# Graph layer on eight cores: the last 32 rows of the streamed panels spread over all partitions, a row ring counted in bytes, and one store for each output pair

## Chip, cores and metric

One Trainium2 chip, all eight NeuronCores. Each core runs the same program on its own eighth of the result; nothing is sent between cores. The metric is device microseconds of the slowest core.

## The reference

A graph convolution over a dense 8192 x 8192 matrix, a residual and a layer norm, all in float32:

```python
deg = adj.sum(axis=1)                       # row sums, 8192
dis = (deg + 1e-8) ** (-0.5)
a_norm = dis[:, None] * adj * dis[None, :]
h = a_norm @ x                              # x: 8192 x 256
y = x + h @ W.T + b                         # W: 256 x 256
out = (y - mean(y)) / sqrt(var(y) + 1e-5)   # over the 256 columns
```

Each core needs its own part of adj for the product, and the whole rows of all others for their degrees.

## The kernel before

A core owns 1024 rows of the result, eight panels of 128. For every row of the other 7168 (56 far panels of 128 rows, FAR) it needs the degree, and for that it streams the whole rows: `rows[j]`, 128 x 8192, as two chunks of 4096 columns (2 MB each) into `row_ring`, which has four slots. 112 such loads are the bulk of the 278 MB that a core reads. The last panel comes in five chunks of 4096, 2048, 1024, 768 and 256 columns. Chunks are numbered through: 108 and 109 are those of panel 54, 110 to 114 those of panel 55, the last. SP issues all of them; a chunk may be issued when the one that held its slot has been summed by both readers.

Each chunk is summed by two engines: ACT (L309) takes the left half, with an activation that accumulates, DVE (L369) the right half. When a panel's chunks are summed, DVE adds the parts to the degree (L375), POOL raises it to -1/2 (L252), and ACT multiplies the panel's 128 rows of x with it (L319). The parts of adj that multiply x (128 x 1024 for each far panel) come with x in loads of four panels, which ACT issues into `col_ring`. PE multiplies them for 53 panels (MAIN) into four PSUM banks (L443), and the own panels in between, whose degrees come from column sums that POOL adds up.

The last three panels (TAIL) take another way round: their x is multiplied with W first (`tail_y`, at the start, L453), so that behind the 53rd panel PE can turn the sum so far to the output's shape (L481, from `h_t`), add the residual with an identity product (L486), and then add each tail panel as eight products, one for each own panel t, of 128 rows by 128 columns with 256 columns of `tail_y` (L493). Panels 53 and 54 are scaled by ACT, the last one by DVE (L400). The eight outputs lie in eight different PSUM banks. As soon as output t is complete, DVE (t even: L405, L407) or ACT (t odd: L341) makes its variance; in three batches (t 0 to 3, 4 and 5, 6 and 7) DVE forms var_eps (L414), POOL its power (L283), and ACT (L346) and DVE (L422) normalise into `res`. SP stores pairs of outputs, 256 KB each (L229): after the first batch two of them, after the others one each.

On DVE the last panel's degree and scaling stand ahead of all statistics; on POOL its power stands ahead of the three powers of the norm; on PE each tail panel's eight products wait for that panel's scaling.

Of the kernel before, what the change touches and what calls it, by code (L numbers as in the profile page):

```python
# [25 lines left out]
F32 = mybir.dt.float32  # L26
# [4 lines left out]
P = 128  # L31
N = 8192
# [15 lines left out]
LAST_WIDTHS = (CHUNK, CHUNK // 2, CHUNK // 4, 3 * CHUNK // 16, CHUNK // 16)  # L48
SLOTS = 4
# [12 lines left out]
ACT_NORMS = ((2, 3), (5,), (7,))  # L62
DVE_NORMS = ((0, 2), (4, 5), (6, 7))
PAIR = 2


def chunks_of(j):

    widths = LAST_WIDTHS if j == FAR - 1 else (CHUNK,) * CHUNKS
    starts = [sum(widths[:c]) for c in range(len(widths))]  # L70
    return [(j * CHUNKS + c, start // CHUNK, slice(start % CHUNK, start % CHUNK + width))
            for c, (start, width) in enumerate(zip(starts, widths))]
# [7 lines left out]
def chunks_until(j):  # L80

    return chunks_of(j)[-1][0] + 1


def build_program():
# [5 lines left out]
    tail_xt = nc.dram_tensor("tail_xt", [P, TAIL, HALVES, P], F32, kind="ExternalInput").ap()  # L91
    w_t = nc.dram_tensor("w_t", [P, HALVES, D], F32, kind="ExternalInput").ap()
# [4 lines left out]
    with ctx:  # L97
# [6 lines left out]
        row_ring = sb("row_ring", [P, SLOTS, CHUNK])  # L104
# [10 lines left out]
        tail_y = sb("tail_y", [P, TAIL, D])  # L115
        sums = sb("sums", [P, FAR, 1 + 2 * len(LAST_WIDTHS)])
        deg = sb("deg", [P, OWN + FAR])
        dis = sb("dis", [P, OWN + FAR])
# [18 lines left out]
        xw_ps = ps[:, H_BANKS:H_BANKS + TAIL, 0:D]  # L137
        deg_ps = ps[:, BANKS - 1, 0:OWN]
        bias_ps = ps[:, BANKS - 1, 0:D]
# [9 lines left out]
        rows_in = [sem(f"rows_in{s}") for s in range(SLOTS)]  # L149
# [15 lines left out]
        bias_ready = sem("bias_ready")  # L165
        xw_done = sem("xw_done")
# [23 lines left out]
        CONSTS_IN, CONSTS_MADE = 16 * 3, 7  # L190
# [12 lines left out]
        def rows_landed(n):  # L203

            return rows_in[n % SLOTS], 16 * (n // SLOTS + 1)

# [7 lines left out]
        def _(sp):  # L214
# [3 lines left out]
            for j in range(FAR):  # L218
                for n, half, columns in chunks_of(j):
                    if n >= SLOTS:  # L220
                        sp.wait_ge(act_summed, n - SLOTS + 1)
                        sp.wait_ge(dve_summed, n - SLOTS + 1)  # L222
                    sp.dma_start(row_ring[:, n % SLOTS, 0:columns.stop - columns.start], rows[j, :, half * CHUNK + columns.start:half * CHUNK + columns.stop])\  # L223
                        .then_inc(rows_in[n % SLOTS], 16)
# [306 lines left out]
```

## Time and profile before

| | |
|---|---|
| time, median of 2 runs | 827.33 us (827.3 to 827.37) |
| the profiled execution | 827.62 us |
| its span on the slowest core (core 2) | 826.1 us |
| spans of the eight cores | 822.1 to 826.1 us |
| PE / DVE / ACT / POOL busy | 44% / 34% / 31% / 23% of the span |
| read from HBM, mean rate | 277.09 MB, 337 GB/s |

No engine is busy for half of the span, so the chain of waits and the timeline of the last 25 us say more than the busy shares. Times in rows are microseconds from the start of the core's span. A PE product of float32 shows as two MATMUL instructions (two passes), each with a weight load of its own (PEld). Engines with a q behind the name (SPq, ACTq) are the sequencers that issue transfers.

### The profile page before, as it was taken

Reading aid. Unit: us, or ns where it says so; the run is one execution under the profiler, and the core shown is the slowest. Engines: PE = TensorE matmul, PEld = TensorE weight load, DVE = VectorE, ACT = ScalarE, POOL = GpSimd, SP = SyncE. Lnnn points to the kernel's source line nnn. Section 1 sums busy time; section 2 is a strip of 40 time slices with the busy share of each in tenths; the row PEclk is TensorE's granted clock in tenths of the full one; section 3 lists DMA queues with packets and bytes.
Section 4 is the critical chain, followed back from the end, with each engine's and each line's share of the span. In section 5 each row is a group of like instructions: output and inputs, shape, how many; then the busy total and the mean of one; then the engine's idle time right before and its main releaser. Section 6 shows DMA issues by size and latency. Waiting matters only on the chain.

```text
span 826.1 us, 3054 instructions; the slowest of 8 cores (822.1 to 826.1 us)
## 1 busy us (share of the span) xinstructions
PE 359.5 (44%) x614; PEld 154.8 (19%) x614; DVE 281.6 (34%) x196; ACT 256.2 (31%) x307; POOL 193.7 (23%) x137
## 2 busy tenths in 40 slices
PE   0205252533444443525334534335253445269885
PEld 0102120211111111212111211112121112134354
DVE  0243432332333324324323233243243242343344
ACT  0122332332333324324323233233243232353344
POOL 0893211121211212211212112122112121340001
PEclk9857667675766786766767576756766567769989
DMA  9999999999999999999999999999999999999993
GB/s 275 342 346 340 342 341 345 344 346 344 345 342 344 349 346 345 345 345 342 346 346 349 347 343 343 346 348 344 349 346 349 346 342 342 347 347 348 345 329 107
DMA packets 19750, 278.35 MB, mean 337 GB/s; under 512 B 2193, under 2 KB 2322, under 8 KB 3346
## 3 DMA queue, kind: packets, MB, share of 16 engines
q1 hardware_dynamic: 17424, 241.18, 84.8%
q10 hardware_dynamic: 2306, 36.96, 13.0%
q14 instruction: 15, 0.12, 0.1%
q8 instruction: 5, 0.08, 0.0%
HBM read 277.09 MB, written 1.05 MB: 337 GB/s over the span
## 4 chain that ended last, share of the span: by engine, by line
DMA 90%; DVE 8%; issue 1%; PE 0%; SPq 0%; ACT 0%; DVEq 0%; POOLq 0%; POOL 0%; ACTq 0%
DMA row_ring<-rows 90%; DVE sums L369 8%; PE ps L493 0%; DVE stats L405 0%; SPq L217 0%; ACT row_ring L309 0%; POOLq L97 0%; DVEq L368 0%; POOL dis L252 0%; ACT squares L341 0%; SPq L222 0%; ACT res L346 0%; SPq L223 0%; DVE mean_var L407 0%; DVE tail_y L400 0%
## 5 line engine op out<-in xcount | busy, mean ns | idle before, releaser
L443 PE MATMUL ps<-col_ring 128*128 128x512 f32 x424 | 303.6, 883 | 428.0 <-ACT col_ring L319 428.0
L369 DVE TENSOR_REDUCE sums<-row_ring 128x1 f32<-128x2048 f32 (+2 forms) x115 | 256.4, 2230 | 500.1 <-DMA row_ring<-rows 500.1
L309 ACT ACTIVATE row_ring<-row_ring 128x2048 f32<-128x2048 f32 (+2 forms) x115 | 214.5, 1865 | 522.0 <-DMA row_ring<-rows 521.8
L443 PEld LDWEIGHTS ps<-col_ring 128*128 128x128 f32 x424 | 118.8, 295 | 611.5 <-issue 611.5
L252 POOL TENSOR_TENSOR dis<-deg,minus_half 128x1 f32<-128x1 f32 x56 | 32.7, 584 | 598.1 <-DVE deg L375 598.1
L248 POOL TENSOR_TENSOR col_sum<-col_sum,col_ring 128x1024 f32<-128x1024 f32 x56 | 131.0, 2338 | 1.0
L443 PE MATMUL ps<-own 128*128 128x512 f32 x64 | 27.6, 592 | 0.0
L319 ACT ACTIVATE col_ring<-col_ring,dis 128x256 f32<-128x256 f32 x53 | 26.1, 493 | 2.3 <-POOL dis L252 2.3
L309 ACT ACTIVATION_READ_ACCUMULATOR row_ring<-row_ring 128x1 f32 x115 | 21.4, 187 | 0.0
L453 PE MATMUL ps<-wt_sb,xt_sb 128*128 128x256 f32 x12 | 4.8, 583 | 27.0 <-DVE wt_sb L358 27.0
L443 PEld LDWEIGHTS ps<-own 128*128 128x128 f32 x64 | 12.2, 190 | 15.3 <-issue 15.3
L261 POOL TENSOR_TENSOR col_sum<-col_sum,own 128x1024 f32<-128x1024 f32 x6 | 14.6, 2432 | 0.9
L309 ACT ACT_TABLE_LOAD x1 | 1.3, 1283 | 36.5 <-DMA row_ring<-rows 36.5
L493 PE MATMUL ps<-tail_y,col_ring 128*128 128x256 f32 x48 | 11.0, 382 | 3.1 <-ACT tail_y L319 2.1
L375 DVE TENSOR_REDUCE deg<-sums 128x1 f32<-128x5 f32 (+1 forms) x56 | 8.8, 158 | 5.9 <-ACT row_ring L309 0.3
L493 PEld LDWEIGHTS ps<-tail_y,col_ring 128*128 128x128 f32 x48 | 9.0, 190 | 5.0 <-issue 3.8
L354 DVE TENSOR_REDUCE wt_mean<-wt_sb 128x2 f32<-128x512 f32 x1 | 0.7, 686 | 24.2 <-DMA xt_sb<-tail_xt 24.2
L453 PEld LDWEIGHTS ps<-wt_sb,xt_sb 128*128 128x128 f32 x12 | 3.6, 312 | 27.8 <-issue 27.0
L481 PE MATMUL ps<-wt_sb,h_t 128*128 128x256 f32 x32 | 7.1, 381 | 1.8 <-DVE h_t L383 1.8
L257 POOL TENSOR_TENSOR col_sum<-own 128x1024 f32<-128x1024 f32 x1 | 2.3, 2341 | 21.6 <-DMA own<-own_colx 21.6
L481 PEld LDWEIGHTS ps<-wt_sb,h_t 128*128 128x128 f32 x32 | 6.0, 190 | 3.3 <-issue 2.6
L264 POOL TENSOR_TENSOR res<-own,bias_sb 128x2048 f32<-128x2048 f32 x1 | 4.5, 4489 | 0.0
(41 smaller groups left out, 47.8 us busy)
## 6 DMA issues: line engine op xcount, KB each, us to landing
row_ring<-rows SPq DMA_DIRECT2D x111, 2048.0 KB, 24.5
col_ring<-far_colx ACTq DMA_DIRECT2D x13, 2560.0 KB, 18.5
own<-own_colx SPq DMA_DIRECT2D x2, 2560.0 KB, 17.1
col_ring<-far_colx ACTq DMA_DIRECT2D x1, 2176.0 KB, 17.8
row_ring<-rows SPq DMA_DIRECT2D x1, 1024.0 KB, 17.9
out<-res SPq DMA_DIRECT2D x4, 256.0 KB, 2.7
row_ring<-rows SPq DMA_DIRECT2D x1, 512.0 KB, 13.0
xt_sb<-tail_xt ACTq DMA_DIRECT2D x1, 384.0 KB
```

Of the source, the lines that this page charges most:

```text
L248: pool.tensor_tensor(col_sum[:, :], col_sum[:, :], col(j), ALU.add).then_inc(col_sum_done, 1)
L252: pool.tensor_tensor(dis[:, OWN + j:OWN + j + 1], deg[:, OWN + j:OWN + j + 1], minus_half[:, 0:1], ALU.pow).then_inc(dis_done, 1)
L261: pool.tensor_tensor(col_sum[:, :], col_sum[:, :], own[:, t, 0:OWN_ROWS], ALU.add)\
L264: pool.tensor_tensor(res[:, :, :], own[:, :, OWN_ROWS:COLX], bias_sb[:, None, :].to_broadcast([P, OWN, D]), ALU.add).then_inc(residual_don ...
L309: act.activation(part, part, ACT.Copy, accum_out=sums[:, j, 1 + 2 * c:2 + 2 * c])\
L319: act.activation(scaled, scaled, ACT.Copy, scale=dis[:, OWN + j:OWN + j + 1]).then_inc(x_scaled, 1)
L369: dve.tensor_reduce(sums[:, j, 2 + 2 * c:3 + 2 * c], row_ring[:, n % SLOTS, width // 2:width], AX_X, ALU.add).then_inc(dve_summed, 1)
L375: dve.tensor_reduce(deg[:, OWN + j:OWN + j + 1], sums[:, j, 0:1 + 2 * len(chunks_of(j))], AX_X, ALU.add).then_inc(deg_done, 1)
L443: ins = pe.matmul(h_ps(h, i), x[:, h * P:(h + 1) * P], columns[:, i * BANK:(i + 1) * BANK], start=first, stop=last)
L453: ins = pe.matmul(xw_ps[:, k, :], xt_sb[:, k, h, :], wt_sb[:, h, :], start=h == 0, stop=h == HALVES - 1)
L481: pe.matmul(out_ps[t], h_t[:, h, t * P:(t + 1) * P], wt_sb[:, h, :], start=h == 0, stop=False)
L493: ins = pe.matmul(out_ps[t], col(MAIN + k)[:, t * P:(t + 1) * P], tail_y[:, k, :], start=False, stop=k == TAIL - 1)
```

## The change

- The last far panel is split. Its first 96 rows ("rest") still come as rows on 96 partitions, in chunks of 4096, 2048, 1024 and 1024 columns. Its last 32 rows ("quad") come behind it as `quad_rows`: each row is cut into four pieces of 2048 columns, which lie 32 partitions apart, so that all 128 partitions hold a piece; chunks of 1024, 768 and 256 columns.
- The quad's degree needs a sum over four partitions: PE multiplies the partial sums with `same_row`, a 128x128 matrix of ones where two partitions hold the same row (made on POOL at the start with seven affine_selects), and DVE adds up the seven columns of the product. So all four copies of a row have its degree.
- For the products of the quad, `quad_cols` (128 KB, a new load at the start on ACT's queue) holds the 32 rows by 1024 columns four outputs at a time, on four groups of 32 partitions, and `tail_y` gets a fourth part with the 32 rows of x times W, four times over. Output t uses partitions 32(t mod 4) onward: 32 rows by 128 columns, 256 columns out.
- The rest is scaled by POOL, not by DVE; the quad's power is on POOL as well, its scaling on DVE.
- The row ring is counted in columns (16384, four chunks of 4096), up to five chunks in flight, so that small chunks don't hold a whole slot.
- Normalisation of t 0 and 1 moves from DVE to ACT, that of 2 and 3 from ACT to DVE, and each pair is stored by itself as soon as it is there.

The core of the diff:

```diff
-LAST_WIDTHS = (CHUNK, CHUNK // 2, CHUNK // 4, 3 * CHUNK // 16, CHUNK // 16)
-SLOTS = 4
+PANEL_WIDTHS = (CHUNK, CHUNK)
+REST_WIDTHS = (CHUNK, CHUNK // 2, CHUNK // 4, CHUNK // 4)
+QUAD_WIDTHS = (1024, 768, 256)
+RING = 4 * CHUNK
+IN_FLIGHT = 5
...
-ACT_NORMS = ((2, 3), (5,), (7,))
-DVE_NORMS = ((0, 2), (4, 5), (6, 7))
+ACT_NORMS = ((0, 1), (5,), (7,))
+DVE_NORMS = ((2, 4), (4, 5), (6, 7))
...
+def chunks_free_before(n):
+    first = n
+    while first > 0 and PLAN[n][4] - PLAN[first - 1][4] + PLAN[first - 1][2] <= RING and n - first + 2 <= IN_FLIGHT:
+        first -= 1
+    return first
...
 # SP
+            for pair in range(OWN // PAIR):
+                sp.wait_ge(act_normalised, (2, 2, 3, 4)[pair])
+                if pair > 0:
+                    sp.wait_ge(dve_normalised, pair)
+                sp.dma_start(out[pair, :, :, :], res[:, pair * PAIR:(pair + 1) * PAIR, :]).then_inc(out_stored, 16)
...
 # POOL, behind the loop over the far panels
+            pool.wait_ge(dis_done, FAR)
+            pool.wait_ge(xw_read, 1)
+            pool.tensor_tensor(tail_y[0:REST, TAIL - 1, :], tail_y[0:REST, TAIL - 1, :],
+                               dis[0:REST, OWN + FAR - 1:OWN + FAR].to_broadcast([REST, D]), ALU.mult)\
+                .then_inc(rest_scaled, 1)
+            pool.wait_ge(deg_done, FAR + 1)
+            pool.tensor_tensor(dis[:, OWN + FAR:OWN + FAR + 1], deg[:, OWN + FAR:OWN + FAR + 1], minus_half[:, 0:1],
+                               ALU.pow).then_inc(quad_dis_done, 1)
...
 # DVE, behind the loop over the far panels
-            dve.wait_ge(dis_done, FAR)
-            dve.tensor_scalar(tail_y[:, TAIL - 1, :], tail_y[:, TAIL - 1, :], dis[:, OWN + FAR - 1:OWN + FAR],
+            for c in range(len(chunks_of(FAR))):
+                sum_chunk(FAR, c)
+            dve.wait_ge(quad_deg_summed, 1)
+            dve.tensor_reduce(deg[:, OWN + FAR:OWN + FAR + 1], quad_deg_ps, AX_X, ALU.add).then_inc(deg_done, 1)
+            dve.wait_ge(quad_dis_done, 1)
+            dve.tensor_scalar(tail_y[:, TAIL, :], tail_y[:, TAIL, :], dis[:, OWN + FAR:OWN + FAR + 1],
                               None, ALU.mult).then_inc(last_scaled, 1)
...
 # PE, behind panels 53 and 54
+            pe.wait_ge(rest_scaled, 1)
+            for t in range(OWN):
+                pe.matmul(out_ps[t], col(FAR - 1)[0:REST, t * P:(t + 1) * P], tail_y[0:REST, TAIL - 1, :],
+                          start=False, stop=False)
+                if t == OWN // 2 - 1:
+                    pe.wait_ge(act_summed, len(PLAN))
+                    pe.wait_ge(dve_summed, len(PLAN))
+                    pe.matmul(quad_deg_ps, same_row[:, :], sums[:, FAR, 0:1 + 2 * len(QUAD_WIDTHS)],
+                              start=False, stop=False, skip_group_check=True).then_inc(quad_deg_summed, 1)
+            pe.wait_ge(last_scaled, 1)
+            for t in range(OWN):
+                first = t % QUADS * QUAD
+                pe.matmul(out_ps[t], quad_cols[first:first + QUAD, t // QUADS, :], tail_y[first:first + QUAD, TAIL, :],
+                          start=False, stop=True).then_inc(out_sum_done, 1)
```

PE's instructions from the 53rd panel to the end, before (x counts products, of two passes each):

```order
L443 MATMUL ps<-col_ring 128x512 x16
L481 MATMUL ps<-wt_sb,h_t 128x256 x16
L486 MATMUL ps<-res,identity 128x256 x8
L493 MATMUL ps<-tail_y,col_ring 128x256 x24
L97 UNCONDITIONAL_BRANCH
```

And with the change, the same stretch of PE:

```order
L520 MATMUL ps<-col_ring 128x512 x16
L563 MATMUL ps<-wt_sb,h_t 128x256 x16
L568 MATMUL ps<-res,identity 128x256 x8
L572 MATMUL ps<-tail_y,col_ring 128x256 x16
L576 MATMUL ps<-tail_y,col_ring 128x256 x4
L581 MATMUL ps<-sums,same_row 128x7
L576 MATMUL ps<-tail_y,col_ring 128x256 x4
L586 MATMUL ps<-tail_y,quad_cols 128x256 x8
```

The three tail panels' 24 products remain (16 and 4 + 4), the degree product of the quad stands between the halves of the last eight, and eight more products stand behind them.

On DVE, the last panel up to the first statistics, with the change:

```order
L441 TENSOR_REDUCE sums<-row_ring 96x1 x4
L448 TENSOR_REDUCE deg<-sums 96x1
L441 TENSOR_REDUCE sums<-row_ring 128x1 x3
L475 TENSOR_REDUCE deg<-ps 128x1
L477 TENSOR_SCALAR tail_y<-tail_y,dis 128x256
L482 BN_STATS stats<-ps 128x6
```

Before, five sums (L369), one degree (L375) and the scaling (L400) stood here; now DVE's scaling is that of the quad, behind a degree that is read from PSUM.

POOL's last instructions with the change, from the powers of the last panels on:

```order
L309 TENSOR_TENSOR dis<-deg,minus_half 128x1 x6
L309 TENSOR_TENSOR dis<-deg,minus_half 96x1
L340 TENSOR_TENSOR tail_y<-tail_y,dis 96x256
L344 TENSOR_TENSOR dis<-deg,minus_half 128x1
L348 TENSOR_TENSOR rstd<-var_eps,minus_half 128x4
L348 TENSOR_TENSOR rstd<-var_eps,minus_half 128x2 x2
```

The two in the middle, the scaling of the rest and the quad's power, are new there; the power of the last panel (now of its 96 rows) and the three of the norm were there before.

## Rows read from the trace of the kernel before

**Rows 1.** The page: span, GB/s in 40 slices of the span, chain by engine.
```profile
span 826.1 us, 3054 instructions; the slowest of 8 cores (822.1 to 826.1 us)
...
GB/s 275 342 346 340 342 341 345 344 346 344 345 342 344 349 346 345 345 345 342 346 346 349 347 343 343 346 348 344 349 346 349 346 342 342 347 347 348 345 329 107
...
DMA 90%; DVE 8%; issue 1%; PE 0%; SPq 0%; ACT 0%; DVEq 0%; POOLq 0%; POOL 0%; ACTq 0%
```

**Rows 2.** Chain of waits of core 2, from 800 us: start, us, what.
```profile
813.20 0.25 ACT row_ring L309
...
813.63 0.49 ACT row_ring L309 x3
...
814.28 0.18 DVE deg L375
...
814.59 0.56 POOL dis L252
...
815.24 0.36 DVE tail_y L400
...
815.74 1.98 PE ps L493 x8
```

**Rows 3.** Timeline of core 2: start, us, engine, line, instruction [idle before <-releaser].
```profile
802.52 2.29 DVE L369 TENSOR_REDUCE sums<-row_ring 128x1 f32<-128x2048 f32 x1 [3.44 <-DMA row_ring<-rows]
...
808.50 2.29 DVE L369 TENSOR_REDUCE sums<-row_ring 128x1 f32<-128x2048 f32 x1 [3.42 <-DMA row_ring<-rows]
...
815.74 3.69 PE L493 MATMUL ps<-tail_y,col_ring 128*128 128x256 f32 x16 [1.02 <-DVE tail_y L400]
816.52 0.43 DVE L405 BATCH_NORM_STATS2 stats<-ps 128x6 f32<-128x256 f32 x1 [0.92 <-PE ps L493]
...
820.54 0.16 DVE L414 SCALAR_TENSOR_TENSOR var_eps<-deg,mean_var 128x2 f32<-128x2 f32 x1 [0.17 <-DVE mean_var L407]
```

**Rows 4.** SP's transfers at the end, and the stores' durations at their line.
```profile
821.41 1.82 SPq L229 DMA_DIRECT2D out<-res  x4
...
L229 SPq DMA_DIRECT2D out<-res x4: 348/348/432, 821.4 to 822.9; - x4
```

**Rows 5.** A stretch of the tail: PE, PEld, DVE, ACT, POOL busy, PEclk, DMA share, GB/s.
```profile
812.00:814.00 2.00, 2.00 (x11) 1.77 (x10) 1.61 (x4) 1.62 (x8) 0.00 (x0) 1.00 0.21 66
```

**Rows 6.** Timeline of the start, up to the first row chunk.
```profile
1.79 0.29 POOL L242 TENSOR_SCALAR_AFFINE_SELECT identity<-identity 128x128 f32<-128x128 f32 x1 [0.21 <-POOL identity L240]
...
23.72 2.34 POOL L257 TENSOR_TENSOR col_sum<-own 128x1024 f32<-128x1024 f32 x1 [21.63 <-DMA own<-own_colx]
...
32.83 0.41 DVE L363 COPY bias_sb<-ps 128x256 f32<-128x256 f32 x1
...
36.52 2.29 DVE L369 TENSOR_REDUCE sums<-row_ring 128x1 f32<-128x2048 f32 x1 [3.28 <-DMA row_ring<-rows]
```

**Rows 7.** Groups from 800 us by shape: count, busy us, mean ns, idle before.
```profile
L493 PE MATMUL ps<-tail_y,col_ring 128*128 128x256 f32 x48 | 11.0, 382 | 3.1 <-ACT tail_y L319 2.1 <-DVE tail_y L400 1.0
...
L369 DVE TENSOR_REDUCE sums<-row_ring 128x1 f32<-128x1024 f32 x1 | 1.2, 1221 | 0.2 <-DMA row_ring<-rows 0.2
...
L407 DVE BATCH_NORM_AGGREGATE mean_var<-stats 128x2 f32<-128x6 f32 x4 | 0.7, 182 | 0.4
L422 DVE TENSOR_TENSOR res<-ps,rstd 128x512 f32<-128x512 f32 x1 | 0.7, 693 | 0.0
L369 DVE TENSOR_REDUCE sums<-row_ring 128x1 f32<-128x512 f32 x1 | 0.7, 686 | 0.0
```

**Rows 8.** Groups of the whole span by shape, POOL.
```profile
L248 POOL TENSOR_TENSOR col_sum<-col_sum,col_ring 128x1024 f32<-128x1024 f32 x56 | 131.0, 2338 | 1.0
...
L279 POOL TENSOR_TENSOR res<-res,root 128x2048 f32<-128x2048 f32 x1 | 3.6, 3603 | 0.1
```

**Rows 9.** The own degrees on PE, their line: ns min/median/max, first and last start.
```profile
L471 PEld LDWEIGHTS ps<-ones,col_sum x16: 190/192/193, 731.4 to 733.4; 128*128 128x128 f32 x16
L471 PE MATMUL ps<-ones,col_sum x16: 167/251/251, 731.8 to 733.4; 128*128 128x1 f32 x16
```

More of the change, by code:

```diff
@@ L61, with widths_of, partitions_of, row_plan @@
 BATCHES = ((0, 4), (4, 6), (6, 8))
-ACT_NORMS = ((2, 3), (5,), (7,))
-DVE_NORMS = ((0, 2), (4, 5), (6, 7))
+ACT_NORMS = ((0, 1), (5,), (7,))
+DVE_NORMS = ((2, 4), (4, 5), (6, 7))
 PAIR = 2
-def chunks_of(j):
[L69 to L72, printed above, removed]
+def widths_of(j):
+    return PANEL_WIDTHS if j < FAR - 1 else REST_WIDTHS if j == FAR - 1 else QUAD_WIDTHS
+def partitions_of(j):
+    return REST if j == FAR - 1 else P
+def row_plan():
+    plan, at = [], 0
+    for j in range(FAR + 1):
+        column = 0
+        for width in widths_of(j):
+            if at % RING + width > RING:
+                at += RING - at % RING
+            plan.append((j, column, width, at % RING, at + width))
+            column, at = column + width, at + width
+    return plan
+PLAN = row_plan()
+def chunks_of(j):
+    return [n for n in range(len(PLAN)) if PLAN[n][0] == j]
+def chunks_free_before(n):
[3 more added lines that the diff above has]
+    return first
 def columns_added_by(j):
@@ L217, in _ @@
                 sp.dma_start(own[:, i * per:(i + 1) * per, :], own_colx[i, :, :, :]).then_inc(own_in[i], 16)
[L218 to L224, printed above, removed]
-            for g, (first, last) in enumerate(BATCHES):
-                sp.wait_ge(act_normalised, sum(len(panels) for panels in ACT_NORMS[:g + 1]))
-                sp.wait_ge(dve_normalised, g + 1)
-                for pair in range(first // PAIR, last // PAIR):
-                    sp.dma_start(out[pair, :, :, :], res[:, pair * PAIR:(pair + 1) * PAIR, :]).then_inc(out_stored, 16)
+            for j in range(FAR + 1):
+                for n in chunks_of(j):
+                    _, column, width, at, _ = PLAN[n]
+                    freed, used = chunks_free_before(n), partitions_of(j)
+                    if freed > 0:
+                        sp.wait_ge(act_summed, freed)
+                        sp.wait_ge(dve_summed, freed)
+                    source = rows[j, 0:used, column:column + width] if j < FAR else quad_rows[:, column:column + width]
+                    sp.dma_start(row_ring[0:used, at:at + width], source).then_inc(rows_in[n % IN_FLIGHT], 16)
+            for pair in range(OWN // PAIR):
[3 more added lines that the diff above has]
+                sp.dma_start(out[pair, :, :, :], res[:, pair * PAIR:(pair + 1) * PAIR, :]).then_inc(out_stored, 16)
             sp.wait_ge(out_stored, 16 * (OWN // PAIR))
@@ L305, in sum_chunk @@
             def sum_chunk(j, c):
-                n, _, columns = chunks_of(j)[c]
-                part = row_ring[:, n % SLOTS, 0:(columns.stop - columns.start) // 2]
+                n = chunks_of(j)[c]
+                _, _, width, at, _ = PLAN[n]
+                used = partitions_of(j)
+                part = row_ring[0:used, at:at + width // 2]
                 act.wait_ge(*rows_landed(n))
-                act.activation(part, part, ACT.Copy, accum_out=sums[:, j, 1 + 2 * c:2 + 2 * c])\
+                act.activation(part, part, ACT.Copy, accum_out=sums[0:used, j, 1 + 2 * c:2 + 2 * c])\
                     .then_inc(act_summed, 1)
@@ L325, in scale_own @@
                     act.activation(own_x(t), own_x(t), ACT.Copy, scale=dis[:, t:t + 1]).then_inc(own_x_scaled, 1)
[L327 removed]
+            for j in range(FAR + 1):
                 for c in range(len(chunks_of(j))):
                     sum_chunk(j, c)
[L330 removed]
+                    if c == 0 and 0 < j < FAR:
                         scale(j - 1)
@@ L454, in _ @@
                                     start=h == 0, stop=h == HALVES - 1)
+            pe.wait_ge(quad_xt_copied, 1)
+            for h in range(HALVES):
+                ins = pe.matmul(xw_ps[:, TAIL, :], quad_xt[:, h, :, :].rearrange("p q r -> p (q r)"), wt_sb[:, h, :],
+                                start=h == 0, stop=h == HALVES - 1)
             ins.then_inc(xw_done, 1)
```

88 lines of the change are left out of this document (57 added, 31 removed).

## The prediction

> **What bounds the kernel now.** I read the page's chain first: nine tenths of the span are row loads, and the slices show the 16 DMA engines full at about 345 GB/s nearly to the end [rows 1]. So up to about 800 us only bytes count, and a change that adds none to the row stream can't alter that stretch. What it can alter is the tail. There the chain on the slowest core [rows 2] reads: the chunk of 768 columns lands by 813.20 (the last but one, chunk 113), its sums and those of the last chunk are done near 814.1, then degree at 814.28, POOL's power at 814.59, the scaling at 815.24, and PE begins the last panel's eight products at 815.74. From the landing that is 2.54 us. The products come in two passes each: 16 instructions in 3.69 us, 0.231 us apart [rows 3]. DVE's first statistics start 0.78 us behind PE's start, its last var_eps ends at 820.70 (820.54 + 0.16), 4.18 us after the first, and the span ends 5.4 us after that [rows 3]. In between, SP issues four stores back to back from 821.41, the last one from 822.88 (821.41 + 1.82 - 0.35), 0.49 us apart [rows 4].
>
> One more view matters: the stretches of the tail [rows 5]. From 812 to 814 the DMA share is 0.21 and 66 GB/s move: most engines have run out, and some three (0.21 x 16) still carry their parts. They set the landings. Chunk 109 landed at 802.5, chunk 110 at 808.5 [rows 3]: 5.98 us for 4096 columns of 128 rows. From there to chunk 113 it took 4.71 us for 2048 + 1024 + 768 columns, 1.23 ns a column.
>
> **The change, part by part.** I carry one clock through, that of core 2 before.
>
> 1. *More bytes.* quad_cols adds 128 KB at the start, on engines that are full: at 344 GB/s 0.38 us, unhidden. It also holds back the constants, DVE gets a 256-wide copy, and PE four more passes. DVE was done with its setup at 33.24 (32.83 + 0.41) and the first row chunk landed at 36.52 [rows 6]: 3.3 us of slack. If the setup overran that by a few us, chunk 0 would be summed later, but then three chunks of some 6 us each are still queued on the DMA engines, so nothing starves. Seven affine_selects of 0.29 us with gaps of 0.21 make 3.5 us on POOL, which has nothing to do until 23.72 [rows 6]. Cost: nothing. The ring in bytes gives the same waits for equal chunks (four of 4096 columns fill it), so the first 110 chunks cost nothing either way; at the end it lets the small chunks be issued a chunk or two earlier, which can't help three engines that already have work queued.
>
> 2. *The rest of the panel (96 rows).* Its first chunk has three quarters of the bytes: 802.5 + 0.75 x 5.98 + 0.38 = 807.4. The three behind it have 4096 columns of 96 rows, worth 3072 of 128: at 1.23 ns 3.8 us, so all landed by 811.2. But DVE sums by columns, not by rows: 2.29 + 1.22 + 0.69 + 0.69 us [rows 7] with some 0.1 between them, ending at 812.5; ACT, with the scaling of the panel before in its row, ends slightly ahead of that. Degree 812.5; power 0.31 later, 812.8 to 813.4 (0.55); then the new multiply on POOL, 96x256. No such row exists. The nearest is the same operation with a broadcast at 128x2048, 3.60 us [rows 8]: an eighth is 0.45. The add of 128x1024 at 2.34 gives 0.59. I take 0.55 with a start gap of 0.1; range 0.45 to 0.75. PE starts the rest at 814.15, after the same 0.15 as from the scaling at 815.59 to 815.74. By then PE is through with panel 54, whose scaling follows chunk 110 on ACT: its 3.69 us begin 2.5 us behind that landing, 809.9, and end at 813.6.
>
> 3. *PE's order.* Four products (eight passes) until 816.0. Then the degree product of same_row, which waits for all sums. Those are ready: the quad's 2048 columns land by 811.2 + 2.5 = 813.7, the last reduce ends by 814.4. The nearest rows are the own degrees, 128x1: 16 passes that start from 731.8 to 733.4, 0.21 us a product, with weight loads of 0.19 [rows 9]. I take 0.3 (0.2 to 0.45, the latter with two weight loads exposed). Then the other four rest products until 818.15. Meanwhile DVE, POOL and DVE turn the sum into scaled rows: product out at 816.4, reduce 816.5 (0.15 behind, as L397 is behind the own degrees), power 816.8, scaling 817.45, PE at 817.95, by the steps from degree to PE in [rows 2]. PE is busy until 818.15, so it is PE's queue and not the last bytes that sets the start of the quad products: 818.15 against 815.74, **2.4 us later**. This is where the gain of a shorter last load goes: the 96 rows cost PE the full 3.69 us, as many passes as 128 did, behind a slower scaling on POOL, and the quad comes on top.
>
> 4. *The quad products.* Eight of 32 rows on four row groups, 16 passes. Bounds: no overlap beyond today's is 0.231 us a pass, 3.69 us; if only weight loads limit, 0.19. How much more the row groups overlap no row here shows. It matters little, as the readers behind are DVE's: four pairs of 0.43 + 0.18 [rows 3, 7], three var_eps of 0.16, with their issue gaps (0.1 after bn_stats, 0.06 to 0.17 after the others) about 3.7 us from the first statistics to the last var_eps even if all sums stood ready, against 4.18 today. I take 3.9. The Trainium skill ("TensorE: Matmul & The Clock Gate", Part 3) has four row tiles of K=32 at 3.07 times the rate of one by one. By that the products would take an estimated 1.2 us, and the sum would be 0.2 us lower, since DVE's 3.7 us stands. Between full-height and 32-row products the array has to change over; the nearest row is the time by which a pass outlasts its pitch, 0.38 - 0.23 = 0.15 us [rows 3, 7], which I add (0 to 0.4). The skill's "TensorEngine Tiling (Array Packing)", Key Properties, says that changing the tiling mode drains TensorE, which speaks for the addition; without it the sum would be 0.15 lower. So the last var_eps ends at 818.15 + 0.15 + 0.78 + 3.9 = 823.0: **2.3 us later** than 820.70.
>
> 5. *Stores.* Pair 0 is now normalised by ACT alone and leaves before DVE has begun to normalise. The other three follow at SP's spacing of 0.49 after DVE's first normalisation (0.69 [rows 7]), so the last issue comes about 0.75 + 2 x 0.49 = 1.73 us after the last var_eps; before it was 2.18 (822.88 - 820.70). That would win 0.45; but the 1 MB has to be moved as well, 3 us at some 345 GB/s, so I take **0.4** (0.2 to 0.6).
>
> **Sum.** 2.3 - 0.4 = 1.9 us later, with the 0.38 of part 1 in it. The profiled execution took 827.6 with a span of 826.1; the runs shown have a median of 827.33. So 827.33 + 1.9 = **829.2 us**. Taking all unknowns at their ends (multiply -0.1/+0.2, degree product -0.1/+0.15, changeover -0.15/+0.25, statistics -0.2/+0.3, stores -0.2/+0.2): 828.4 to 830.3.
>
> **Rivals.**
>
> *A. The rest does not hold PE.* If it is scaled early enough, only the quad's own chain counts: sums 814.4, degree product 814.55 to 814.8, reduce 815.0, PE at 816.4, last var_eps 816.4 + 0.15 + 0.78 + 3.9 = 821.2, less 0.4: 827.33 + 0.5 - 0.4 = 827.4, no different from before. It decides if the rest's products start 1.75 us earlier, at 812.4. For it: which engines lag differs between cores, whose spans differ by 4 us [rows 1], and POOL might be quicker. Against: DVE's 4.9 us of sums are fixed, so chunk 110 would have to land in some 2.7 instead of 4.5 us. With the stores at their best it ends at 827.2. Chance 0.17, mostly its near half, 827.4 to 828.4.
>
> *B. The row groups don't overlap, and lose what the full array has.* If a weight load for a 32-row tile is not hidden behind the running pass, each pass costs 0.19 + 0.23 = 0.42 us, 16 of them 6.7 instead of 3.69; the statistics then follow PE and take 4.18 + 3.0 = 7.2 us instead of the forecast's 3.9: 829.2 + 3.3 = 832.5. For it: PE hides a load only while another pass runs, and the first loads here wait for last_scaled with nothing running. Against: four tiles stand in turn. Half of that is 831. Chance 0.13.
>
> *C. The change doesn't do what it says:* quads at the old pitch, 0.231. Then the statistics take 4.18 instead of 3.9: 829.5. That lies in the forecast's range and has its chance in it.
>
> *D. Loads of 96 rows go over fewer engines.* Three MB over 12 engines instead of 16 would take a third longer on each: a third of the 4.5 + 3.8 us of part 2, 2.8 us: 832. At one engine the kernel would be over 100 us longer (3 MB at 344/16 GB/s), slower by far over 2%. For it: no load in this trace has 96 rows. Against: nothing here; the Trainium skill ("DMA: Bandwidth & Descriptors", Why a DMA increments its semaphore by 16 and not by 1) puts a tile of 96 partitions on all 16. Chance 0.04, of which 0.01 beyond 2%.
>
> **How the numbers follow.** Forecast 0.66, A 0.17, B 0.13, D 0.04. The forecast alone spans 828.4 to 830.3. To leave out no more than 2 in 10, the range takes A's near half, down to just under its 827.4, and B's half-way, 831: **827.3 to 831.2**. What a measurement of this kernel can tell from no change is about 2%, 16.5 us: all cases but D's far end lie within it: faster 0.01, same 0.97, slower 0.02.
>
> **What would show it.** The rest's first product near 814 (6.8 us behind the landing of the 96x4096 chunk), eight passes, the 128x7 product, eight passes, then the quads with hardly a gap; DVE waiting for PE and not for a load. PE idle before the quads, waiting for last_scaled, would mean that the bytes or the degree chain set the end (A). A quad pitch above 0.3 us shows B; a landing of the 96x4096 chunk more than 5 us behind the chunk before, D. A gap in DMA before 800 us would break part 1.

## The result, and the profile after

The kernel became slower: 837.62 us (median of 7 runs, 835.34 to 840.39) against 827.33 (6 runs), a ratio of 1.0124, interval 1.0106 to 1.0141. Forecast were 829.2, at most 831.2. That it would stay within 2% was right; but of the 10.3 us only some 2 are in the sum that the forecast made.

The page's rows first, as [rows 1] shows them of before:

```profile
span 837.7 us, 3152 instructions; the slowest of 8 cores (832.0 to 837.7 us)
...
GB/s 276 345 339 342 340 342 342 344 344 344 345 339 350 343 342 343 347 343 341 348 348 350 340 344 347 347 343 348 345 347 349 342 343 342 347 347 347 345 197 81
```

Up to the 38th slice hardly anything has changed. In the 39th (795.8 to 816.7 us here, 784.8 to 805.5 before) 197 GB/s move where 329 moved before. The stretches of core 1, the slowest, say how. The first line is one of the kernel before (core 2), for comparison. Columns are as in [rows 5]; the last three are the granted PE clock, the share of time that the DMA engines are busy, and GB/s:

```profile
795.00:800.00 5.00, 5.00 (x24) 4.41 (x25) 2.29 (x1) 2.40 (x3) 0.22 (x1) 1.00 1.00 338
...
795.00:800.00 5.00, 4.54 (x21) 4.06 (x22) 1.87 (x3) 1.71 (x1) 0.55 (x1) 1.00 1.09 259
800.00:805.00 5.00, 5.00 (x25) 4.41 (x24) 0.58 (x1) 0.69 (x3) 0.00 (x0) 1.00 0.95 186
805.00:810.00 5.00, 4.51 (x21) 3.61 (x20) 0.19 (x1) 0.20 (x1) 0.00 (x0) 1.00 0.92 197
810.00:815.00 5.00, 0.00 (x0) 0.00 (x0) 2.25 (x2) 1.80 (x2) 0.55 (x1) 0.83 0.73 201
815.00:820.00 5.00, 1.16 (x3) 1.01 (x4) 3.69 (x3) 3.71 (x6) 0.00 (x0) 0.50 0.18 60
```

From 800 to 810 the engines are busy for 92 to 95% of the time and yet carry 186 and 197 GB/s, a little over half of the 338 before. (A packet counts whole in the stretch where it starts, so a share can pass 1, as in the stretch ahead of these.) Up to 810 hardly any engine has run out of work: each transfer takes longer. In the trace's packets the median piece of 16 KB takes 1.1 to 1.3 us in these stretches, where pieces of chunk 109 and of 96-row loads are mixed; from 100 to 700 us, with 128-row loads alone, it was 0.69.

The timeline of the same core from there on, to be held against [rows 3]:

```profile
798.30 2.29 DVE L441 TENSOR_REDUCE sums<-row_ring 128x1 f32<-128x2048 f32 x1 [3.13 <-DMA row_ring<-rows]
...
809.81 2.29 DVE L441 TENSOR_REDUCE sums<-row_ring 128x1 f32<-128x2048 f32 x1 [9.22 <-DMA row_ring<-rows]
...
816.30 4.59 DVE L441 TENSOR_REDUCE sums<-row_ring 96x1 f32<-96x2048 f32 x4 [3.95 <-DMA row_ring<-rows]
...
818.84 5.99 PE L572 MATMUL ps<-tail_y,col_ring 128*128 128x256 f32 x16 [9.33 <-ACT tail_y L387]
...
822.18 0.61 POOL L340 TENSOR_TENSOR tail_y<-tail_y,dis 96x256 f32<-96x256 f32 x1 [0.20 <-POOL dis L309]
...
824.39 0.29 DVE L441 TENSOR_REDUCE sums<-row_ring 128x1 f32<-128x128 f32 x1 [0.85 <-DMA row_ring<-quad_rows]
...
824.66 1.89 PE L576 MATMUL ps<-tail_y,col_ring 96*128 96x256 f32 x8
...
826.53 1.97 PE L576 MATMUL ps<-tail_y,col_ring 96*128 96x256 f32 x8
...
828.44 1.15 PE L586 MATMUL ps<-tail_y,quad_cols 32*128 32x256 f32 x16
829.24 0.43 DVE L482 BATCH_NORM_STATS2 stats<-ps 128x6 f32<-128x256 f32 x1 [1.14 <-PE ps L586]
...
832.93 0.16 DVE L491 SCALAR_TENSOR_TENSOR var_eps<-deg,mean_var 128x2 f32<-128x2 f32 x1 [0.17 <-DVE mean_var L484]
...
833.28 1.87 SPq L278 DMA_DIRECT2D out<-res  x4
```

Chunk 109, a whole one, lands 11.5 us behind chunk 108 (9.9 in the mean over the cores), not some 6: loads of 96 rows are in flight behind it. That load, chunk 110, lands 6.5 us later still, and DVE begins the last sums at 824.39; before, the last chunk's sums were through near 814.1. PE, with no panel to work on for 9.33 us, starts panel 54 at a lower clock (0.50 in the last stretch above): 5.99 us for 16 passes like those that took 3.69 in [rows 3]. From the rest's first product on it is the forecast's picture: rest, degree product, rest, quads without a gap.

Over all cores (landings as the trace records them), the last chunk arrives at 820.9 in the mean where it was 811.5; the latest core's at 824.3 where it was 813.4. From its own last landing to its end a core takes 13.8 us in the mean, 12.5 before. So nearly all of the loss lies in the loads, and about 1.3 us behind them.

### The profile page after: what moved, and what is told of

Read it like the earlier page. It is cut to its first block, busy times and chain, and to the rows that moved or that the text cites. A ratio compares the mean times of both kernels' runs of the same rounds, so it can differ in the third digit from the quotient of the medians.

```text
span 837.7 us, 3152 instructions; the slowest of 8 cores (832.0 to 837.7 us)
## 1 busy us (share of the span) xinstructions
PE 363.5 (43%) x636; PEld 157.9 (19%) x636; DVE 283.3 (34%) x200; ACT 257.0 (31%) x311; POOL 197.1 (24%) x148
## 3 DMA queue, kind: packets, MB, share of 16 engines
HBM read 277.22 MB, written 1.05 MB: 332 GB/s over the span
## 4 chain that ended last, share of the span: by engine, by line
DMA 85%; DVE 8%; PE 2%; POOL 2%; issue 1%; ACT 0%; another core or an unknown queue 0%; ACTq 0%; POOLq 0%; DVEq 0%; SPq 0%
DMA row_ring<-rows 82%; DVE sums L441 7%; DMA quad_cols<-quad_colx 3%; POOL col_sum L304 1%; PE ps L572 1%; PE ps L530 1%; PE ps L576 0%; POOL res L321 0%; ACT row_ring L377 0%; DVE tail_y L432 0%; DVE wt_mean L424 0%; PE ps L586 0%; ACT squares L409 0%; DVE stats L482 0%
## 5 line engine op out<-in xcount | busy, mean ns | idle before, releaser
L441 DVE TENSOR_REDUCE sums<-row_ring 128x1 f32<-128x2048 f32 (+4 forms) x117 | 257.5, 2203 | 498.1 <-DMA row_ring<-rows 496.1
L377 ACT ACTIVATE row_ring<-row_ring 128x2048 f32<-128x2048 f32 (+4 forms) x117 | 215.7, 1843 | 536.3 <-DMA row_ring<-rows 534.2
L309 POOL TENSOR_TENSOR dis<-deg,minus_half 128x1 f32<-128x1 f32 (+1 forms) x56 | 32.7, 584 | 601.5 <-DVE deg L448 601.5
L377 ACT ACTIVATION_READ_ACCUMULATOR row_ring<-row_ring 128x1 f32 (+1 forms) x117 | 21.8, 186 | 0.0
L530 PE MATMUL ps<-wt_sb,xt_sb 128*128 128x256 f32 x12 | 5.3, 625 | 33.5 <-DVE wt_sb L429 33.5
L530 PEld LDWEIGHTS ps<-wt_sb,xt_sb 128*128 128x128 f32 x12 | 3.8, 330 | 34.4 <-issue 33.5
L377 ACT ACT_TABLE_LOAD x1 | 1.3, 1283 | 29.4 <-DMA row_ring<-rows 29.4
```

Source lines behind the costliest of these rows:

```text
L309: pool.tensor_tensor(dis[0:used, OWN + j:OWN + j + 1], deg[0:used, OWN + j:OWN + j + 1], minus_half[0:used, 0:1], ALU.pow).then_inc(dis_do ...
L377: act.activation(part, part, ACT.Copy, accum_out=sums[0:used, j, 1 + 2 * c:2 + 2 * c])\
L441: dve.tensor_reduce(sums[0:used, j, 2 + 2 * c:3 + 2 * c], row_ring[0:used, at + width // 2:at + width], AX_X, ALU.add).then_inc(dve_summed, 1)
L530: ins = pe.matmul(xw_ps[:, k, :], xt_sb[:, k, h, :], wt_sb[:, h, :], start=h == 0, stop=h == HALVES - 1)
```

## The experiments

Chips stream at slightly different speeds (the kernel before takes 827.3 to 843.6 us on the five that were used), so each kernel is compared with the kernel before on the same chip. The times in the expectations mean the first chip, where it takes 827.33. Three theories stood against each other for the slow loads: **P**, a load that writes fewer partitions than 128 moves fewer bytes in the time; **S**, the spacing of the 96 rows in memory; **Q**, the small chunks and the deeper queue at the end. A fourth, called C in the expectations (not the prediction's C), said that the loads only shift the loss and PE's clock in the wait makes it.

**Loads alone.** A kernel that does nothing but load: ten stretches of eight loads of 4096 columns, four in flight.

```diff
+ for name, used, first in (("all128", 128, 0), ("part112", 112, 0), ("part96", 96, 0), ("part64", 64, 0), ("part32", 32, 0), ...):
+     for n in range(8):
+         sp.dma_start(ring[first:first + used, n % 4, :], source[n, 0:used, 0:4096])
```

> Nothing of the layer is computed here: the kernel only loads, in ten stretches of eight loads each (4096 columns of 16 KB rows, four in flight, all cores alike), and stores zeros. The stretches differ in the partitions written: 128; 112; 96; 64; 32; 96 from partition 32 on; 96 from a packed source (rows 16 KB apart instead of 32 KB); 128 from a source whose rows lie 24 KB apart (so that each engine's first row is as far from the next one's as with 96 rows); halves of 64 in turn; 128 again. Theory P (the partitions written set the rate): 128 gives about 345 GB/s also from the 24 KB source, 96 gives about 200 GB/s in all three forms, 64 and 32 less still, and halves in turn stay below 345. Rival S (the spacing of the source rows): the 24 KB source at 128 partitions is as slow as 96, about 200, and packed 96 differs from plain 96. Rival Q (96 is not slow by itself, only in the last panel beside the small loads): every stretch from 96 on gives about 345 GB/s or falls only with its size, by 2 us a load at most.

The stretches of core 7, in this order: 128, 112, 96, 64 and 32 partitions, partitions 32 to 127, 96 rows from a source without gaps, 128 rows at another source pitch, halves of 64 partitions in turn, 128 again. Columns: start and end, length, POOL, PE clock, DMA share, GB/s.

```profile
15.00:50.00 35.00, 0.00 (x0) 1.00 1.00 329
65.00:110.00 45.00, 0.00 (x0) 1.00 1.01 240
125.00:165.00 40.00, 0.00 (x0) 1.00 1.01 234
180.00:215.00 35.00, 0.00 (x0) 1.00 1.01 208
225.00:240.00 15.00, 0.00 (x0) 1.00 1.03 210
255.00:295.00 40.00, 0.00 (x0) 1.00 1.00 224
315.00:350.00 35.00, 0.00 (x0) 1.00 1.01 244
370.00:405.00 35.00, 0.00 (x0) 1.00 1.00 338
420.00:448.00 28.00, 0.00 (x0) 1.00 1.01 212
465.00:498.00 33.00, 0.00 (x0) 1.00 0.99 343
```

That the shape of the load is enough is shown, as P has it: at a DMA share of 1.0 throughout, the rate falls from 329 to 234 with 96 partitions and to 208 with 64, though 96 were expected at about 200. With 112 it depends on the core: 246 to 289 from 70 to 100 us, core 7 the lowest. S falls (a source without gaps gives 244, another pitch 338; how rows are dealt to the engines, which S took as known, no view shows), and Q is not needed: nothing here is small or deeper queued.

**The same bytes on 128 partitions.** The changed kernel, but the rest's 96 x 8192 values come as 128 x 6144, in chunks of 3072, 1536, 768 and 768 columns. PE, POOL and the quad stay as they are. The sums over the spread pieces are not put together again, so the degrees of these 96 rows are left out.

```diff
-REST_WIDTHS = (CHUNK, CHUNK // 2, CHUNK // 4, CHUNK // 4)
+REST_WIDTHS = (3072, 1536, 768, 768)
...
-                    source = rows[j, 0:used, column:column + width] if j < FAR else quad_rows[:, column:column + width]
+                    used = P
+                    source = (rows[j, 0:used, column:column + width] if j < FAR - 1 else rest_rows[:, column:column + width]
+                              if j == FAR - 1 else quad_rows[:, column:column + width])
```

> The changed kernel, but the rest's 96 rows are laid out as 128 partitions of 6144 columns (3 MB as before, chunks of 3072, 1536, 768, 768), and summed so; the degrees of these 96 rows are then not the right ones, all else is computed. Theory P: last chunk at about 814.5, and my forecast's mechanism (PE's queue) holds: 828 to 830.5. Rival S (source rows 6 to an engine, 192 KB apart, as in the changed kernel): slow as that, 835 to 839. Rival Q: the same small loads at the end, 835 or more.

844.17 against 839.75, 1.0051 [1.0033, 1.0068]: 4.4 us more, where theory P had 0.7 to 3.2. The changed kernel had not run on this chip, so both went to another one, together with the next experiment.

> Again the changed kernel with the rest's 96 rows laid out as 128 partitions of 6144 columns (the degrees of these rows are not the right ones), now on one chip with the changed kernel. Theory P: 5 to 8 us under the changed kernel, 2 to 4 us over the kernel before; what is left is PE's queue (about 2 us), the start (about 1) less the stores. Rival C (the wait and PE's clock, not the loads): within 2 us of the changed kernel.

> The changed kernel as it is, beside the others of this job, since chips differ in how fast the row stream runs. All theories: 1.0 to 1.4% over the kernel before.

There the changed kernel took 841.89 against 832.47, 1.011 [1.009, 1.0129], and the spread one 834.16, 1.0029 [1.0014, 1.0043]. So 7.7 of the 9.4 us go with the loads of 96 rows; 1.7 remain, so C falls. From chunk 106 to the last landing it takes 37.2 us in the mean over the cores in the one and 29.4 in the other; in two kernels on this chip whose row loads are as before (the start load and the stores alone, below) it takes 29.1. The stretches of the spread kernel (core 0, columns as above for core 1):

```profile
800.00:805.00 5.00, 5.00 (x25) 4.38 (x25) 2.29 (x1) 2.40 (x3) 0.00 (x0) 1.00 0.99 324
805.00:810.00 5.00, 5.00 (x25) 4.41 (x24) 2.44 (x2) 2.00 (x2) 0.34 (x1) 1.00 0.91 296
```

and its tail on the timeline, the forecast's chain almost alone:

```profile
819.36 1.97 PE L579 MATMUL ps<-tail_y,col_ring 96*128 96x256 f32 x8 [1.52 <-POOL tail_y L343]
821.16 0.29 PE L584 MATMUL ps<-sums,same_row 128*128 128x7 f32 x2
821.30 1.97 PE L579 MATMUL ps<-tail_y,col_ring 96*128 96x256 f32 x8
...
823.20 1.15 PE L589 MATMUL ps<-tail_y,quad_cols 32*128 32x256 f32 x16
```

**The rest's rows whole, on 128 partitions.** 32 rows of another panel come along, 1 MB more.

```diff
+                    used = P
                     source = rows[j, 0:used, column:column + width] if j < FAR else quad_rows[:, column:column + width]
```

> The changed kernel, but the rest's four loads fetch all 128 rows on 128 partitions (the last 32 are fetched and not used), 1 MB more from HBM. Theory P: the loads run at full rate again, the rest's last chunk lands at about 812, the quad's near 816.5 (3 us for the extra MB), and the time falls to 829 to 832 in spite of the additional bytes. Rival S or Q (small loads, five in flight, the ring): nothing gets better and the extra MB costs 3 us: 840. Rival C (PE's clock in the wait is the loss, the loads only shift it): 836 to 840.

847.22 against 839.75, 1.0081 [1.0057, 1.0104]: 7.5 us more, where theory P had 1.7 to 4.7, a miss. It is 3.05 us above the spread kernel on the same chip, and 1.05 MB at 344 GB/s are 3.05 us. With medians of four and five runs that scatter by 2 to 3 us the agreement to two digits is luck, but loads on 128 partitions cost about their bytes. The 4.4 us that remain are those of the spread kernel, which has no load of 96 rows either.

**The kernel before, its last panel in 96 rows.** 1 MB less to read, and nothing else of the change.

```diff
-                    sp.dma_start(row_ring[:, n % SLOTS, 0:...], rows[j, :, ...])
+                    used = P if j < FAR - 1 else 96
+                    sp.dma_start(row_ring[0:used, n % SLOTS, 0:...], rows[j, 0:used, ...])
```

> The kernel before, with one edit: the five loads of the last panel fetch 96 of its 128 rows (1 MB less; the sums of the other 32 partitions are those of old data, so the last 32 rows' degrees are wrong). Theory P: slower although it loads less, the last chunk lands some 5 us later: 831 to 834. Rivals Q and C: 1 MB less is 2.5 to 3 us less: 824 to 825.

846.3 against 839.75, 1.0076 [1.005, 1.0102]: a quarter of a panel less, and 6.5 us more. Here Q and C fall, which had it faster by the bytes. A stretch of it (core 2) reads like those of the changed kernel:

```profile
805.00:810.00 5.00, 5.00 (x25) 4.40 (x24) 2.29 (x1) 2.40 (x3) 0.00 (x0) 1.00 0.96 193
```

**The same in mid-stream.** Panel 29 in 96 rows, whole chunks before and behind it.

```diff
+                    used = P if j != FAR // 2 else 96
```

> The kernel before with the two loads of one panel in the middle (the 29th) fetching 96 of 128 rows, 1 MB less; the degrees of the other 32 rows are not the right ones. Theory P: 3 MB at 200 to 235 GB/s instead of 4 MB at 345, so 1 to 3.5 us slower, and chunks behind it land late by as much. Rival (the loss is one of the end of the stream alone, where the engines run out one by one): 2.5 to 3 us faster, by the bytes.

844.72 against 840.82, 1.0048 [1.0029, 1.0067], 3.9 us more, a little over P's 3.5; the rival, a loss at the end of the stream alone, falls. By its stretches (core 5) the stream falls to 193 and comes back:

```profile
430.00:435.00 5.00, 0.00 (x0) 0.00 (x0) 2.13 (x2) 1.68 (x2) 2.62 (x2) 0.50 1.03 351
435.00:440.00 5.00, 1.08 (x2) 0.59 (x3) 2.29 (x1) 2.40 (x3) 0.23 (x1) 0.50 1.02 229
440.00:445.00 5.00, 4.36 (x8) 1.50 (x6) 0.00 (x0) 0.00 (x0) 0.00 (x0) 0.75 0.99 193
...
460.00:470.00 10.00, 3.64 (x6) 1.08 (x4) 4.73 (x3) 4.40 (x5) 2.86 (x2) 0.67 0.99 354
```

Two loads of 1.57 MB at 193 GB/s take 8.15 us each, two of 2.10 MB at 344 take 6.10: 4.1 us more together. The landings show that the end of the stream pays the same. In mid-stream chunks 50 to 80 take 221.2 us in the mean over the cores, against 216.5 in each of two kernels on the same chip whose middle is whole: 4.7 more. At the end, with the last panel in 96 rows, chunk 106 to the last landing takes 33.5 us; with whole loads it took 29.1 to 29.4 in four kernels on three other chips: 4.1 to 4.4 more. What is left of that kernel's 6.5 us lies largely behind the last landing, 14.0 us to the end in the mean, where the kernel before has 12.5. And the 7.7 above are no other price: there the comparison is with the same 3.15 MB on 128 partitions, 16.3 us at 193 GB/s against 9.1 at 344, which is 7.2.

**What short loads lack.** Loads alone again: 128 partitions by 4096 and by 1024 columns, 64 partitions with 8192 columns each (meant as two rows), 120 partitions, 16, quarters of 32 in turn, 96 and 32 asked for back to back, 128 again.

```diff
+ load(slot, ring[0:64, slot, :].rearrange("p (a f) -> p a f", a=2), src[n, 0:64, :].rearrange("p (a f) -> p a f", a=2))
...
+ load(slot, ring[0:96, slot, 0:4096], src[n, 0:96, 0:4096])
+ load(slot, ring[96:128, slot, 0:4096], src[n, 96:128, 0:4096])
```

> The run computes nothing: it fetches rows in stretches, one after the other, and stores zeros. What is still open is what a load of fewer partitions runs short of. Theory P (the rate goes by how many different partitions are written): 64 partitions with two rows each stay at about 207 GB/s, 120 partitions give 260 to 310, 16 partitions less than 207, quarters of 32 partitions in turn about 207 to 235, and 96 and 32 partitions asked for back to back stay near 235, since the two are not fetched as one. Rival R (the rate goes by rows per load, 128 against fewer): 64 partitions with two rows each give about 345. Rival B (bytes in flight): narrow rows on 128 partitions (a quarter of the bytes a load) fall below 300, where theory P keeps them near 340.

Stretches of core 4 in this order (columns as for the first kernel of loads):

```profile
10.00:50.00 40.00, 0.00 (x0) 1.00 1.00 323
60.00:70.00 10.00, 0.00 (x0) 1.00 0.94 300
80.00:150.00 70.00, 0.00 (x0) 1.00 1.02 210
165.00:230.00 65.00, 0.00 (x0) 1.00 0.94 201
245.00:255.00 10.00, 0.00 (x0) 1.00 1.08 116
262.00:282.00 20.00, 0.00 (x0) 1.00 1.00 210
290.00:350.00 60.00, 0.00 (x0) 1.00 1.01 224
370.00:408.00 38.00, 0.00 (x0) 1.00 0.99 331
```

The load for R did not do what it was meant to: both rows of a partition lie side by side in source and ring, and the trace has 64 pieces of 32 KB a load, not 128 of 16. So in every load here rows and partitions go together, and R is not tested; against it speaks only that 64 and 32 rows a load move the same 208 to 210. Narrow rows on 128 partitions move 300 at a share of 0.94. That lies on B's border and below P's 340; but these loads of 0.5 MB move more than those of 1.5 MB on 96 partitions, so bytes in flight are not what the latter lack. 96 and 32 back to back stay at 224: the missing partitions can't be made good by a second load. P as I had put it missed a point as well: 120 partitions give 201, not 260 to 310. The rate is not a smooth function of the count. Of the shapes tried, only all 128 in one load keep it.

**Other parts of the change.** The new load at the start, put alone on the kernel before:

```diff
+            act.dma_start(quad_cols[:, :, :], quad_colx).then_inc(consts_in, 16)
```

> The kernel before with the 128 KB of quad_cols loaded at the start on ACT's queue and waited for with the other constants, and not used. By the bytes alone 0.4 us slower. If the later constants also hold up the ring (DVE's first sum waits for the setup, POOL's chain starts later), 0.7 to 1.3 us slower, as the mean landing of the early chunks of the changed kernel says.

832.72 against 832.47, 1.0002 [0.999, 1.0014]: an interval that holds both nothing and the forecast's 0.38 us. The stores alone, with the exchange of the norms:

```diff
-ACT_NORMS = ((2, 3), (5,), (7,))
-DVE_NORMS = ((0, 2), (4, 5), (6, 7))
+ACT_NORMS = ((0, 1), (5,), (7,))
+DVE_NORMS = ((2, 4), (4, 5), (6, 7))
...
+            for pair in range(OWN // PAIR):
+                sp.wait_ge(act_normalised, (2, 2, 3, 4)[pair])
```

> The kernel before with the third part of the change alone: ACT normalises outputs 0 and 1, DVE 2 and 3, and each pair is stored as soon as it is there. By the trace of the changed kernel the span ends 4.6 us after the last var_eps instead of 5.4: 0.5 to 0.8 us faster than before. Rival (the 1 MB of stores is bound by its transfer, the issue order changes nothing): within 0.2 us of before.

831.56 against 832.47, 0.9984 [0.9974, 0.9995]. It is the one part of the change that pays, and this kernel beats both others: `before` with it is the version to keep. On its timeline the first store leaves 0.11 us behind the end of the last var_eps, where it left 0.71 behind in [rows 3, 4], and the span ends at 830.4:

```profile
825.38 0.16 DVE L415 SCALAR_TENSOR_TENSOR var_eps<-deg,mean_var 128x2 f32<-128x2 f32 x1 [0.17 <-DVE mean_var L408]
...
825.65 1.95 SPq L230 DMA_DIRECT2D out<-res  x4
```

**PE's order and its clock.** The spread kernel without the rest's eight products, so that 96 rows are missing in every output:

```diff
-                pe.matmul(out_ps[t], col(FAR - 1)[0:REST, t * P:(t + 1) * P], tail_y[0:REST, TAIL - 1, :],
-                          start=False, stop=False)
```

> The changed kernel with the rest spread over 128 partitions, without the rest's eight products on PE (all 16 passes are left out, so 96 rows are missing in every output). If PE's queue sets the quad products, as I forecast, they start 1.0 to 1.3 us earlier against the last landing, as soon as the degree chain is through: last landing to end 12.0 instead of 13.1. If the quad's own chain sets them: 13.1 as before.

841.48 against 840.82, 1.0011 [0.9993, 1.003]. Now PE waits for last_scaled:

```profile
826.30 0.36 PE L582 MATMUL ps<-sums,same_row 128*128 128x7 f32 x2 [2.82 <-ACT row_ring L380]
...
828.23 2.09 PE L587 MATMUL ps<-tail_y,quad_cols 32*128 32x256 f32 x16 [1.57 <-DVE tail_y L480]
829.52 0.43 DVE L485 BATCH_NORM_STATS2 stats<-ps 128x6 f32<-128x256 f32 x1 [1.44 <-PE ps L587]
```

The quads start 3.1 us behind the last landing in the mean over the cores, not 3.8 to 4.0 as in the two traces of the spread kernel: the rest does hold PE for 0.7 to 0.9 us. But PE has idled for 2.82 and 1.57 us, the granted clock of this stretch is 0.68, and the quads take 2.09 us instead of 1.15; statistics follow 1.29 us behind PE's start, not 0.80. From landing to end it is 12.9 us in the mean instead of 13.15; I had expected 12.0. Here work that was taken off PE gave back less than its time. The opposite try, 14 products without a use behind panel 53 in the changed kernel to keep PE awake:

```diff
+                if k == 0:
+                    for _ in range(14):
+                        pe.matmul(ps[:, 6, D:2 * D], identity[:, :], res[:, 0, :], start=False, stop=False, skip_group_check=True)
```

> The changed kernel with 14 products more on PE (of the identity, into unused PSUM columns, 6.5 us), behind those of panel 53, where PE stands idle for 6 to 9 us in the trace of the changed kernel and the granted clock shows 0.5 behind it. If that clock is a part of the loss (panel 54's 16 passes took 5.99 us instead of 3.62 on the slowest core), the time from the last landing to the end falls from 13.8 us (mean over the cores) to about 13.1, and the whole by 0.5 to 2 us against the changed kernel, so 0.9 to 1.2% over before. If the loads are all of it: no difference, the products may even cost something on cores whose wait is short.

851.1 against 840.82, 1.0122 [1.0088, 1.0156], no gain over the changed kernel's 1.0124 and 1.011. Panel 54 does run in 3.69 us. But on cores 2 and 7 PE idles again before the rest and pays there, as core 2, the slowest, shows:

```profile
832.82 2.21 PE L579 MATMUL ps<-tail_y,col_ring 96*128 96x256 f32 x8 [2.00 <-POOL tail_y L340]
...
835.11 3.76 PE L579 MATMUL ps<-tail_y,col_ring 96*128 96x256 f32 x8
```

From landing to end it is 14.3 us in the mean, and 13.1 were expected: a miss. These two cores take 16.2 and 17.4, the other six 13.5. So how much of the changed kernel's 13.8 belongs to the clock stays open.

## Why the prediction was wrong

**The step that failed** is the first number of part 2: "Its first chunk has three quarters of the bytes: 802.5 + 0.75 x 5.98 + 0.38 = 807.4". Bytes were taken for time. The load has three quarters of the bytes at less than three quarters of the rate, and the 128-row chunk ahead of it comes late too: chunk 110 landed at 816.2 on the slowest core, and in the mean over the cores 6.5 us later than before (812.8 against 806.3), not about 1 us earlier. In the sum's own terms, in the mean over the cores: chunk 109 came 5.9 us later than before, where 0.38 was allowed; the step from it to chunk 110 took 6.5 us, not 4.5; the three chunks behind it took 5.4, not 3.8; the quad's took 2.7 (2.5). Of the 8.4 us that the sum lacks, 7.7 hang on this, by the spread kernel.

**Rival D** looked at the right place and asked the wrong question. It counted engines, found no reason for fewer than 16, and got 0.04. The engines are all at work indeed (share 0.92 to 1.09), as the Trainium skill ("DMA: Bandwidth & Descriptors", Why a DMA increments its semaphore by 16 and not by 1) has it; each only moves less. Its price, 2.8 us, was too small as well, against 7.7. Its sign, a landing more than 5 us behind the chunk before, did come (6.5), but for another reason. A shape of load that no row of the trace shows should have been bounded from both sides, as POOL's multiply was; for 96 rows only the good side went into the sum.

The Trainium skill bears on this with another page, "SBUF — State Buffer" (Door 1: The DMA port swizzle): bandwidth goes by how many of 16 ports into SBUF the partitions of a transfer reach, and partitions 0 to 63 reach the same eight as 0 to 31. The same page of the Trainium skill (Summary: rules for kernel authors) wants 128 partitions for a DMA-bound transfer. The runs agree where it is plainest: 64 and 32 partitions both move 208 to 210 GB/s against 329, and two halves in turn 212. By its map 96 partitions reach all 16 ports, with twice as many rows on eight of them as on the others; if the fuller eight set the pace at their 208 GB/s, an estimate for 96 would be 208 x 1.5 = 312. Measured are 234, and 201 for 120 partitions, so for the shapes between 64 and 128 the measurement decides. Why they lie so low was not tested. The packets hint at engines that meet at one port: with 128 partitions the quickest tenth of the 16 KB pieces take 0.61 us, with 64 or 32 the median is 1.28, and with 16 it is 2.41, about twice and four times as long. But no view says which engine wrote where.

**Part 1** did not hold in its picture, and its cost is not settled. `quad_cols` holds DVE's setup back to 42.3, and the first chunk, landed by 29.4, waits for it; forecast was a setup done before the landing, with a few us of overrun named as harmless. The changed kernel's timeline has it:

```profile
29.41 1.28 ACT L377 ACT_TABLE_LOAD   x1 [29.41 <-DMA row_ring<-rows]
30.57 0.69 DVE L422 TENSOR_REDUCE wt_mean<-wt_sb 128x2 f32<-128x512 f32 x1 [30.57 <-DMA quad_cols<-quad_colx]
...
41.87 0.42 DVE L434 COPY bias_sb<-ps 128x256 f32<-128x256 f32 x1 [0.92 <-PE ps L541]
```

The queued loads cover most of it, as the text said they would: slices and the run with that load alone show no loss. But chunk 20 lands 0.6 to 1.7 us later (mean over the cores) in every kernel with the whole new start than in those with the old one on the same chip, 0.3 with the load alone. Whether that reaches the end, one trace of each doesn't show.

**The rest of part 2**: with the landing given, right up to PE. From 816.29 the rest's scaling is done 6.50 us later (822.18 + 0.61); forecast were 6.6. POOL's multiply takes 0.61 (0.55). Not foreseen is that PE, starved by the late loads and then at half its clock, is still at panel 54 until 824.66, so the rest's products start 1.9 us behind their scaling.

**Part 3** held: PE's queue sets the quads' start, 3.78 us behind the rest's first product (828.44 - 824.66; 3.84 in the spread kernel), forecast 4.0. The degree product takes 0.29 in the spread kernel (0.3). So rival A is out.

**Part 4** held: the quads need 1.15 us for 16 passes, 0.072 a pass, 3.2 times as fast as the 3.69 of [rows 3]. The Trainium skill ("TensorE: Matmul & The Clock Gate", Part 3) has 3.07 for four row tiles; the trace agrees. Rivals B and C are out. Of the changeover of 0.15 some 0.09 shows: the rest's passes start 0.22 us apart, and the first quad pass starts 0.31 behind the last of them, so whatever the array does at the change costs no more than that here. From the first statistics to the end of the last var_eps it is 3.85 us, forecast 3.9.

**Part 5** was of the right sign and small: 4.6 us from the last var_eps to the end instead of 5.4, and 0.9 us alone (0.4 to 2.2 by its interval), where 0.4 was taken.

**The sum** of +1.9 us is near what the spread kernel shows on one chip, +1.7 (1.2 to 3.6 by its interval); on the other it was +4.4 (2.8 to 5.7), of which some 2.5 are not explained. Even the first is partly luck. The forecast's last landing at 813.7 and end at 828.0 leave 14.3 us between them; the spread kernel takes 13.15, the kernel before 12.5. So the tail grew by 0.6 us and not by 1.6: the quads start 3.8 us behind the last landing (4.6 forecast), and the stores win more. Of the other 1.1 us of the +1.7 the forecast had 0.3, in the landing. Still, in both comparisons the change loses without the slow loads too: in the tail, eight more products and a second degree chain stand where 32 rows' worth of loads were to be won.

## What to carry to other kernels

Where transfers set the time, fill all 128 partitions with every load, and reshape the data for it (96 x 8192 as 128 x 6144) before fewer rows are fetched: 1 MB less cost 6.5 us here. A load of a shape that the trace doesn't have is an unknown price, however small a part of the stream it is; look at busy share and GB/s together, since engines that are busy all the time can be moving little over half (193 GB/s against 344 here). Try the parts of a bundled change apart: the stores alone would have been a gain.

## What was not expected of the hardware

- Rate by partitions of a load on the cores shown, at a share of 1.0 or a little over: 128: 323 to 343 GB/s; 112: 240 (up to 289 on other cores); 96: 224 to 244 (186 to 197 in the kernels' own streams); 64 and 32: 208 to 210; 16: 116. 120 gives 201 at a share of 0.94.
- With 96-row loads in flight behind it, a whole chunk of 128 rows came late too: chunk 109 landed 11.5 us behind chunk 108 on the slowest core, 9.9 in the mean, not some 6.
- After 9.33 us without work PE ran at a granted clock of 0.50, its 1.2 GHz: 16 passes took 5.99 us instead of 3.69. After two waits of 2.82 and 1.57 us the quads took 2.09 instead of 1.15.
